# Attention put in another order, six rows to a transfer piece, and the first dense stage's sums added in DRAM

## The diff under test

1. `dense_rows`: a partition's rows of a pair lie in one piece of 6 rows (2,304 bytes) in DRAM instead of two pieces of 3, in all dense loads and stores.
2. `all1` stores n itself as soon as the tanh has made it; the sum n + diff is no longer made by VectorE. GpSimd issues one transfer per pair that adds diff to the stored rows in DRAM. VectorE waits for that transfer before it writes the same ring slot of diff again.
3. Statistics before attention: all 33 units of sources have theirs in the first pass. Of the destinations' gathers 18 are issued in the first pass and the rest between the adds. One destination tile's statistics are taken in each unit 12 to 110 of `all1`, and at unit 113 the moments of all 198 tiles are made in one block; before, they were made in five blocks in `all1`'s end and `edge1`.
4. Attention: the edge factor is multiplied into the queries in the backward pass and no longer in the loop; keys and values have PSUM banks of their own, as have the sums and the sums turned back; TensorE is a unit further ahead; VectorE sums a unit in the same turn as its scores; ScalarE adds the 1e-6; source moments are made in blocks of 25 and 8 units instead of five of up to 8, destination moments in blocks of 8 and 25.

```diff
-            return table[bass.ds(start, w * U), :].rearrange("(w p j) c -> p w (j c)", p=P, j=J)
+            return table[bass.ds(start, w * U), :].rearrange("(p w j) c -> p w (j c)", w=w, j=J)
...
+        def gather_destinations(pool, first, last):
+            for t in range(first, last):
+                u = t // J
+                if t % J == 0:
+                    wait(pool, dst_got[u % DST_RING], 16 * J * (u // DST_RING))
+                gather(dst_h, x, dst_safe, dst_got[u % DST_RING], (t,))
...
+        EARLY_GATHERS, EARLY_DST = 9, 18
...
-        STATS_EVERY, STATS_LAG, STATS_BESIDE = 4, 20, 24
+        STATS_EVERY, STATS_LAG = 4, 12
...
+                for u in range((DENSE_UNITS - 1 - STATS_LAG) // STATS_EVERY + 1, EDGE_UNITS):
+                    source_stats(dve, u)
...
                 gather_sources(pool, EARLY_GATHERS, E_TILES)
+                gather_destinations(pool, 0, EARLY_DST)
...
-        all1 = Stage(DENSE_UNITS, [dense_rows(h1)], rows=dense_rows(x), norm=True)
+        all1 = Stage(DENSE_UNITS, [dense_rows(h1)], rows=dense_rows(x), norm=True, adds=True)
...
-                    sp.wait_ge(blended, s.first + u + w)
+                    if not s.adds:
+                        sp.wait_ge(blended, s.first_blend + u + w)
...
+                    else:
+                        sp.wait_ge(n_ready, s.first + u + w)
...
+                def add_pair(s, u):
+                    w, k, turn_no = min(2, s.units - u), u % R, u // R
+                    slot = s.pair(k)
+                    pool.wait_ge(stored[slot], s.stores_before[slot] + s.stored_by * (turn_no + 1))
+                    pool.wait_ge(zdiff_done, s.first + u + w)
+                    for dest in s.dests:
+                        pool.dma_start(dest(u, w), pair_of(diff, s, k, w), accum_op=ALU.add).then_inc(added[slot], 16)
...
-                gather(dst_h, x, dst_safe, got_x_dst)
+                for p in range(all1.padded() // 2):
+                    gather_destinations(pool, min(EARLY_DST + 13 * p // 8, E_TILES), min(EARLY_DST + 13 * (p + 1) // 8, E_TILES))
+                    add_pair(all1, 2 * p)
...
+                def destination_stats(i, k):
+                    t = R * (i - 1) + k
+                    dve.wait_ge(dst_got[k // J], 16 * J * i)
+                    made = nc.vector.bn_stats(edge_stats[:, bass.ds(E_TILES + t, 1)], dst_h[:, bass.ds(t, 1)])
...
                     dve.wait_ge(n_ready, number(s, i, k) + w)
+                    if s.adds or s.after is not None and s.after.adds and R * i + k < R:
+                        wait(dve, added[s.pair(k)], s.adds_before[s.pair(k)] + 16 * s.adds * i)
...
-                    if old is not None:
+                    if old is not None and not old[0].adds:
                         blend(*old)
...
-                        if s is all1 and isinstance(i, int):
-                            edge_stats_at(u - STATS_FROM)
-                        if s is edge1:
-                            edge_stats_at(u + STATS_AHEAD)
+                        if s is all1 and (not isinstance(i, int) or STATS_TILE0 <= u < STATS_END):
+                            destination_stats(i, k)
+                        if s is all1 and isinstance(i, int) and u == MOMENTS_AT:
+                            edge_moments()
...
+            BACK_STARTS, BACK_ENDS = (0, 8), (8, EDGE_UNITS)
+            SRC_STARTS, SRC_ENDS = (0, 25), (25, EDGE_UNITS)
...
+                key_by_query(0)
+                for u in range(EDGE_UNITS):
+                    scores(u)
+                    if u + 1 < EDGE_UNITS:
+                        key_by_query(u + 1)
+                    messages(u)
+                    if u:
+                        mix_up(u - 1)
+                    carry(u)
+                    for later in range(SRC_ENDS[0] + 2 * u, min(SRC_ENDS[0] + 2 * u + 2, EDGE_UNITS)):
+                        source_stats(later)
+                    if u == 6:
+                        source_moments(1)
+                mix_up(EDGE_UNITS - 1)
```

More of the change, by code:

```diff
@@ L48 @@
 RING = 8
+DST_RING = 4
 DEEP_RING = 12
@@ L169, in build @@
         src_got = [sem(f"src_got{k}") for k in range(RING)]
-        got_x_dst = sem("got_x_dst")
+        dst_got = [sem(f"dst_got{k}") for k in range(DST_RING)]
         got_h = [sem(f"got_h{i}") for i in range(ROUNDS - 1)]
@@ L456, in _ @@
                         nc.vector.tensor_scalar(order[v % 2][:], apart[v % 2][0:RANK_COLS + 1, 0:U], 256.0, -1.0, ALU.min, ALU.max).then_inc(ordered, 1)
-                    if u % STATS_EVERY == 0 and 0 <= u - STATS_LAG < STATS_EVERY * STATS_BESIDE:
+                    if u % STATS_EVERY == 0 and u >= STATS_LAG:
                         source_stats(dve, (u - STATS_LAG) // STATS_EVERY)
@@ L539, in _, with __init__ @@
                 gather_sources(pool, EARLY_GATHERS, E_TILES)
+                gather_destinations(pool, 0, EARLY_DST)
         until_all1.close()
         class Stage:
-            def __init__(self, units, dests, rows=None, weight=None, x_rows=None, x_here=False, norm=False):
-                self.units, self.dests, self.rows, self.weight, self.x_rows, self.x_here, self.norm = units, dests, rows, weight, x_rows, x_here, norm
+            def __init__(self, units, dests, rows=None, weight=None, x_rows=None, x_here=False, norm=False, adds=False):
+                self.units, self.dests, self.rows, self.weight, self.x_rows, self.x_here, self.norm, self.adds = units, dests, rows, weight, x_rows, x_here, norm, adds
                 self.edge, self.adds_x = weight is not None, x_here or x_rows is not None
                 self.stored_by = 16 * len(dests)
-                self.first = self.slot0 = self.first_edge = self.first_x = 0
+                self.first = self.slot0 = self.first_edge = self.first_x = self.first_blend = 0
                 self.after = self.then = None
-                self.rows_here, self.marks_here, self.x_here_before, self.stores_before = ([0] * PAIRS for _ in range(4))
+                self.rows_here, self.marks_here, self.x_here_before, self.stores_before, self.adds_before = ([0] * PAIRS for _ in range(5))
             def pair(self, k):
@@ L577, in build @@
             q.first, q.slot0 = s.first + s.units, s.slot0 + s.padded()
+            q.first_blend = s.first_blend + s.units * (not s.adds)
             q.first_edge, q.first_x = s.first_edge + s.units * s.edge, s.first_x + s.units * s.adds_x
@@ L584, in build @@
                     there[slot] = here[slot] + each * used[n]
-        ALL_UNITS = end.first
+        ALL_BLENDS = end.first_blend
         def following(s, i, k, d):
@@ L629, in build @@
         SBUF_BIAS = 6
-        STATS_AHEAD, STATS_BLOCK = 12, 8
-        STATS_FROM = DENSE_UNITS - STATS_AHEAD
-        STATS_ENDS = [min((b + 1) * STATS_BLOCK, EDGE_UNITS) for b in range(-(-EDGE_UNITS // STATS_BLOCK))]
+        STATS_UNITS_EACH = R // J
+        STATS_TILE0, STATS_END = R, R + E_TILES
+        MOMENTS_AT = STATS_END + 2
         EARLY_X1 = 3
@@ L920, in norm_unit, with edge_moments @@
                         norm_dve_edges(s, i, k)
[L922 to L947, removed]
+                def destination_stats(i, k):
+                    t = R * (i - 1) + k
+                    dve.wait_ge(dst_got[k // J], 16 * J * i)
+                    made = nc.vector.bn_stats(edge_stats[:, bass.ds(E_TILES + t, 1)], dst_h[:, bass.ds(t, 1)])
+                    if isinstance(i, int) and t == E_TILES - 1:
+                        made.then_inc(e_seen, 1)
+                def edge_moments():
+                    dve.wait_ge(e_seen, EDGE_UNITS + 1)
+                    stats_to_moments(dve, edge_stats, edge_moment, e_step, 0)
+                    dve.wait_ge(e_step, MOMENT_STEPS)
+                    invert_root(dve, edge_moment, e_step, MOMENT_STEPS)
+                    dve.wait_ge(e_step, EDGE_STEPS)
                 def carry(s, i, k):
@@ L1098, in build @@
             NORM_AHEAD = NORM_RING - 1
-            src_stats, src_moment = sb("att_src_stats", [P, RING * J, 6], stack=st), sb("att_src_moment", [P, 5, RING * J], stack=st)
+            src_stats, src_moment = sb("att_src_stats", [P, E_TILES, 6], stack=st), sb("att_src_moment", [P, 5, E_TILES], stack=st)
             dst_stats, dst_moment = sb("att_dst_stats", [P, E_TILES, 6], stack=st), sb("att_dst_moment", [P, 5, E_TILES], stack=st)
-            goes_on, e = ring("goes_on", [M_COLS, U]), ring("e", [P, J * C])
+            goes_on = ring("goes_on", [M_COLS, U])
+            e = [sb(f"att_e{k}", [P, J * C], stack=st) for k in range(NORM_RING)]
             goes_back = [sb(f"att_goes_back{k}", [C, U + 1], stack=st) for k in range(NORM_RING)]
@@ L1111, in build @@
             z_inv, mix = two("z_inv", [P, J, HEADS]), two("mix", [P, J, C])
-            projs = [st.enter_context(nc.psum_tensor(f"att_proj{k}", [P, J, 512], F32)) for k in range(2)]
-            turn = st.enter_context(nc.psum_tensor("att_turn", [P, 512], F32))
```

(158 more changed lines are left out.)

160 lines of the change are left out of this document (60 added, 100 removed).

## The computation

```python
# x: 50000 x 96, src/dst: 12500 edges, dst sorted, edge_attr: 12500 x 96, all float32
h = relu(layernorm(x))
for i in range(3):                                  # message passing, three rounds
    agg = segment_sum((h @ weight[i])[src], dst, 50000)
    r, z, n = gates(agg @ w_ih.T + b_ih, h @ w_hh.T + b_hh)
    h = (1 - z) * n + z * h                         # = n + z * (h - n)
x = x + h
h = relu(layernorm(x))                              # then attention over the edges
Q, K, V = h @ Wq + bq, h @ Wk + bk, h @ Wv + bv     # 8 heads of 12
E = edge_attr @ We + be
s = exp(clip((K[src] * Q[dst] / sqrt(12) * E).sum(-1), -5, 5))
out = x + segment_sum(V[src] * s, dst, 50000) / (segment_sum(s, dst, 50000) + 1e-6)
```

## Where the time went without the edit

| what | from the profile or the trace |
|---|---|
| busy share of the span | PE 84%, DVE 86%, ACT 55%, POOL 36% |
| first pass over x, VectorE's last step of it | ends at 167.4 us |
| `all1` | VectorE's first work at 171.6 us; `edge1`'s first scan at 454.38 us |
| `edge1` | 454.38 us to the next stage's bias at 608.96 us: 154.6 us |
| `all2` | 608.96 us to `edge2`'s first scan at 842.74 us: 233.8 us |
| `edge2` | 842.74 us to the next stage's bias at 965.48 us: 122.7 us |
| attention | first statistics at 1384.93 us, first key product at 1485.35 us, last sum on VectorE ends at 1665.2 us |
| transfers, hardware queue q1 | 177,747 packets, 214.16 MB, 42.2% of 16 engines' span |
| transfers, software queue q0 (GpSimd's) | 19,008 packets, 28.24 MB, 6.8% of 16 engines' span |
| DMA in the first pass, 20 to 140 us | 293 GB/s, engines' share 0.9 or more in nearly every slice |
| 24 statistics of destinations in the chain of waits | 3.94 us |

### One profiled run, no edit

One profiled execution on the slowest core, in us unless ns is written; L12 is line 12 of the kernel. 1 busy time (PEld: TensorE's weight loads), 2 busy tenths in 40 slices (PEclk: granted clock), 3 DMA queues, 4 the chain that ended last, 5 costly groups with the idle time before them and its releaser, 6 DMA issues. The chain is left out here.

```text
span 1681.2 us, 26583 instructions
## 1 busy us (share of the span) xinstructions
PE 1419.0 (84%) x6450; PEld 1057.7 (63%) x6450; DVE 1448.8 (86%) x3479; ACT 922.4 (55%) x1963; POOL 610.8 (36%) x603
## 2 busy tenths in 40 slices
PE   4997899999788899999999999999999926646773
PEld 2443666666566677777777776666667726644552
DVE  3778799999988889999987799999988857778885
ACT  1222888888766667777733466666633315533330
POOL 6770777100000017760000057740000017766665
PEclk9756899999999999999999999999999965566555
DMA  7995566544311146765543388887743225322220
GB/s 186 305 292 174 155 182 179 156 140 141 109 53 57 59 132 199 205 194 163 173 151 120 116 246 252 253 242 215 219 146 125 85 63 148 90 55 78 83 70 22
DMA packets 206309, 253.67 MB, mean 151 GB/s; under 512 B 24523, under 2 KB 182215, under 8 KB 206221
## 3 DMA queue, kind: packets, MB, share of 16 engines
q1 hardware_dynamic: 177747, 214.16, 42.2%
q0 software_dynamic: 19008, 28.24, 6.8%
q10 hardware_dynamic: 9466, 10.27, 2.1%
HBM read 171.18 MB, written 82.38 MB: 151 GB/s over the span
## 5 line engine op out<-in xcount | busy, mean ns | idle before, releaser
L810 PE MATMUL gates<-w_h,h_t 97*128 97x288 f32 x2952 | 852.3, 414 | 32.2 <-DVE n L966 31.6
L810 PEld LDWEIGHTS gates<-w_h,h_t 97*128 97x128 f32 x2952 | 525.6, 191 | 171.3 <-DVE n L966 62.3
L876 ACT ACTIVATE rz<-gates 128x576 f32<-128x576 f32 x492 | 317.9, 646 | 353.5 <-PE gates L814 184.2
L183 POOL DMA_INDIRECT src_h<-h_table,src_row x198 | 203.5, 1028 | 608.6 <-DMA h_table<-n 548.9
L966 DVE TENSOR_TENSOR n<-gates,rz 128x288 f32<-128x288 f32 x492 | 247.1, 502 | 85.9 <-ACT rz L876 79.9
L824 ACT ACTIVATE h_t<-turn 96x384 f32<-96x384 f32 x492 | 234.6, 477 | 28.9 <-PE turn L779 28.6
L779 PE MATMUL turn<-ident,rows_a 128*96 128x128 f32 x1083 | 179.8, 274 | 32.4 <-issue 32.2
L642 POOL DMA_INDIRECT src_h<-out,src_row x99 | 94.2, 951 | 293.3 <-DMA out<-dst_h 253.8
L999 DVE TENSOR_TENSOR diff<-rz,diff 128x576 f32<-128x576 f32 (+1 forms) x249 | 196.9, 791 | 0.0
L814 PE MATMUL gates<-w_f,agg_t 97*128 97x288 f32 x594 | 196.5, 413 | 0.0
L779 PEld LDWEIGHTS turn<-ident,rows_a 128*96 128x96 f32 x1083 | 127.1, 127 | 105.0 <-issue 56.7
(11 more groups left out here) (168 smaller groups left out, 1626.7 us busy)
## 6 DMA issues: line engine op xcount, KB each, us to landing
h_table<-n SPq DMA_DIRECT2D x162, 288.0 KB, 2.5
rows_a<-h_table SPq DMA_DIRECT2D x162, 288.0 KB
x_rows<-in_x SPq DMA_DIRECT2D x65, 288.0 KB
rows_a<-in_x SPq DMA_DIRECT2D x65, 288.0 KB
rows_b<-in_x SPq DMA_DIRECT2D x65, 288.0 KB
out<-n SPq DMA_DIRECT2D x65, 288.0 KB, 3.6
run_marks<-goes_on SPq DMA_DIRECT2D x48, 288.0 KB, 3.7
att_goes_on<-goes_on SPq DMA_DIRECT2D x33, 156.0 KB
```

The source lines that it names most:

```text
L183: nc.gpsimd.indirect_dma_start(dest[:, t], None, table, bass.IndirectOffsetOnAxis(ap=idx[:, t:t + 1], axis=0)).then_inc(done, 16)
L810: last = nc.tensor.matmul(gates[par][:, j, 0:G3], h_t[par][:, P * j:P * (j + 1)], w_h[:], start=True, stop=True)
L876: nc.scalar.activation(rz[:, s.slot(k)], gates[(s.first + k) % 2][:, :, C:G3], ACTF.Sigmoid).then_inc(rz_ready, 1)
```

## On the chip

The edit cost 1.2% of the run time.

The changed kernel takes 1703.29 us (median of 4 runs, 1701.36 to 1704.51) against 1682.28 us: ratio 1.0123, 95% interval 1.0105 to 1.0140. It is slower by 21 us, 1.2%. The profiled execution took 1703.68 us, its span is 1702.0 us.

A forecast was written before the change was run, and what follows sets the result against it. The prediction took VectorE to bound the first dense stage, TensorE to idle behind VectorE in the first edge stage, and GpSimd's scatters to bound the changed attention. Savings 20 + 28 + 4 + 20 = 72 us gave 1610 us, range 1578 to 1645.

The forecast's parts named there:

- The first dense stage, 20 us less: In `all1`, VectorE without the sum but with two statistics goes from 4.11 to perhaps 3.85 us a pair, saving 20 us.
- The first edge stage, 28 us less: In `edge1`, TensorE no longer idles behind VectorE's statistics and moment blocks: 28 of the 31.9 us above the second edge stage go.
- The first pass over x, 4 us less: In the first pass over x, with DMA engines full, pieces longer than 1,152 B may save 4 us.
- The attention, 20 us less: In the attention, VectorE's restarts go and GpSimd's scatters then bound; 20 of their 21.8 us waiting for VectorE go.
- The rival way to slower, dear adding transfers: In `all1`, adds at four times the plain price make a pair 6.8 us, the kernel near 1810 us; slower had 0.08.

## Review

### Why the prediction was wrong

The forecast was 72 us less: 20 in the first dense stage, 28 in the first edge stage, 4 in the first pass over x, 20 in the attention. The kernel took 21 us more.

**The cause.** The change made the kernel 21 us slower because the new attention loop holds a ring through ScalarE's list. After a unit's exponential and a short addition, the next entry of that list is the copy of the turned sources of three units ahead, which TensorE makes last of all in that unit; the next unit's exponential stands behind this copy and a normalisation of 1.18 us, although its scores are ready. So TensorE's whole unit and ScalarE's work ran one after the other, 6.85 us a unit. With the copy taking the sources of two units ahead instead, and nothing else changed, the kernel took 1642.1 us instead of 1703.3, and a unit took 4.81 us. No instruction was removed for these 61.2 us, and TensorE's granted clock was 0.50 in both loops. With the old attention put back whole and the new dense part kept, the kernel took 1638.5 us.

**The first dense stage, 20 us less: right.** The step was that VectorE bounds it at 4.11 us a pair and would need 3.8 once the sum was gone and two statistics had come in. It measured 3.77 us a pair, and the stage 22.4 us less.

**The first edge stage, 28 us less: right, with a part that was not named.** The step was that TensorE stood idle behind VectorE's statistics and moment blocks. They were gone from the stage, TensorE became busy for 39.9 of 40 us, and the stage took 28.3 us less, 126.3 against 122.7 us for the second edge stage. Its granted clock rose as well: it had been between 0.88 and 0.94 in the windows of 40 us from 440 to 600 us, and became 1.00; how much of the 28.3 us goes with the clock is not shown.

**The first pass over x, 4 us less: wrong, +3.0 us.** The step was that longer pieces save time where the DMA engines are full; its 4 us came from no row. The pieces doubled from 1,152 to 2,304 bytes and the hardware queue's packets fell from 19,427 to 12,168 in the 120 us from 20 to 140 us, but the rate only rose from 293 to 299 GB/s. VectorE began the moments of x at 157.3 instead of 156.0 us, and the last three units of source statistics, 1.4 us, stand behind the rows. The Trainium skill, "DMA: Bandwidth & Descriptors" (Specifications), puts the smallest transfer for line rate at 512 B; by that both sizes are large enough, and the rates of this trace agree within 2%.

**The attention, 20 us less: this step failed, it measured +68 us.** The step was that GpSimd's scatters would bound once VectorE's restarts were gone, with 114.2 us busy and 27.1 us of issue, 4.3 us a unit, so that 20 of their 21.8 us of waiting for VectorE could go. It took for granted that the loop would keep up with the scatters, and added up no engine's order of work; the ring can be read from ScalarE's list in the changed code. Measured, the scatters waited 111.4 us for VectorE, and the loop lost 45.7 us by the ring. They did not bound with the ring open either: at 4.81 us a unit they still waited 53.2 us for VectorE, and the chain of waits ran through TensorE. Their busy time, taken as fixed, fell from 114.2 to 97.3 us.

The stretch ahead of the loop lost 21.8 us, which was not in the sum at all. The marks of the backward scans were loaded only once the query product, two turns later, was done, so their four buffers were given back too late. With marks loaded right after the scan the kernel took 1684.3 us, 19.0 less, and the stretch 105.7 us. Why that is 4 us more than before stays open: 75 source tiles now have their statistics ahead of the loop, 12.0 us in the chain of waits where 24 tiles took 3.8, but the old attention behind the new dense part took 105.5 us there too, with only the 24.

**The rival way to slower, dear adding transfers: a wrong mechanism for a right sign.** The kernel came out slower, but not by the adds: their stage gained 22.4 us. From 220 to 400 us the DMA queues show what an add costs. Before, then after (packets, MB, share of 16 engines):

```profile
q1 hardware_dynamic: 23731, 25.74, 46.5%
q0 software_dynamic: 1996, 3.05, 8.0%
```

```profile
q0 software_dynamic: 9218, 17.75, 58.0%
q1 hardware_dynamic: 13705, 28.07, 44.2%
```

Before, 61 gathers took 8.0% of 16 engines' 180 us, 3.8 us each summed over the engines. After, 68 gathers and 48 adds took 58.0%, which leaves 29.4 us an add, if a gather still costs 3.8; 94 plain loads and stores of the same 288 KB took 44.2%, 13.5 us each. So an add costs 2.2 plain transfers, 1.84 us of all 16 engines, where the rival needed four times the software queue's mean price (4.8 us). The engines became full (1.02), but VectorE stayed busy for 99.7 of 100 us beside them, so the price did not show in the stage's time. The prediction had not foreseen full engines here: by its prices, 1.2 us an add beside 2.0 us of loads and stores, they would have been busy for 3.2 us a pair. A plain transfer was cheaper than before, when 88 of them in pieces of 1,152 bytes took 46.5%, 15.2 us each; whether the longer pieces alone did that is not shown.

### What to carry to other kernels

When a loop is put in another order, write down each engine's list for one unit, mark what each entry waits for, and look for an entry that waits for the end of the same turn: everything behind it in that list waits too, ready or not. The profile names it by a mismatch: in ScalarE's groups the idle time stood before the copy (157.7 us) and hardly before the exponential (7.3 us) that the next engine was waiting for. A ring of buffers that is given back by a later consumer than before is shorter than its number of slots says: here four slots given back two turns later cost 19.0 us.

### What was not expected of the hardware

TensorE's clock did not follow its busy share in the attention. With the copy taking the sources of two units ahead, TensorE was busy for 92.8 of 100 us and the granted clock was still 0.50, the lower level of 1.2 GHz:

```profile
1500.00:1600.00 100.00, 92.77 (x430) 83.76 (x430) 71.40 (x170) 43.08 (x126) 59.28 (x61) 0.50 0.19 56
```

In the first dense stage of the kernel before it was 1.00 with 93.1 of 100 us busy. What came before differs: in the run with the copy moved the clock was 1.00 up to 1310 us, then TensorE stood idle for 37.5 us ahead of the attention, the clock fell to 0.50, and it was 0.50 all the way from 1320 to 1640 us. But the kernel before had such an idle stretch too (36.7 us) and a mean clock of 0.59 in its loop, so this alone does not explain it. The Trainium skill, "TensorE: Matmul & The Clock Gate" (Part 1: The HAM clock gate), knows two levels, 1.2 and 2.4 GHz; both windows agree with that, at 0.50 and 1.00. Why the attention stays at the lower one was not tried.
